# One-hot columns and the gate column as zero-stride stationary operands of TensorE, without widened copies

## What was changed

The stationary operand of the one-hot matmul is now read directly from `ohb`, one column with a stride of zero for 64 neurons. Such an operand holds one column only, so a matmul of 128 output partitions is split in two of 64. The transposes of the widened gate become matmuls of the gate column, read with a stride of zero, with the identity. GpSimd's widening copy, VectorE's two copies, their buffers and their semaphores are gone; a semaphore now follows the reciprocal that makes the gate.

```diff
@@ -212,7 +212,6 @@
         qT = room(J0, T).rearrange("p (j t) -> p j t", j=J0)
         v0 = room(TT, QKV0).rearrange("p (t n) -> p t n", t=TT)
         kT = room(J0, T)
-        ohx = kT.bitcast(bf16).rearrange("p (t c n) -> p t c n", t=TT, c=NCOL)
         kT = kT.rearrange("p (j t) -> p j t", j=J0)
         pr = room(2, 768)
         hidT, sqj = pr[:, 0:T], pr[:, T:T + D]
@@ -270,7 +269,7 @@
             return xpT[:, late[0] - n:late[0]]
 
         perm = spare(TT, CAP).rearrange("p (t c) -> p t c", t=TT)
-        permT, grep = (spare(TT, P).rearrange("p (t c) -> p t c", t=TT) for _ in range(2))
+        permT = spare(TT, P).rearrange("p (t c) -> p t c", t=TT)
         xselT = spare(DT, CAP).rearrange("p (t c) -> p t c", t=DT)
         fo, grow, junk = spare(D), spare(T), spare(D)
         xpT = xpT.rearrange("p (s k h q) -> p s k h q", s=2, k=2, h=4)
@@ -607,14 +606,15 @@
                         elif s.startswith("ffn0_m"):
                             c = int(s[6:])
                             if c == 0:
-                                pe.wait_ge(sig("onehot_wide"), 1)
+                                pe.wait_ge(sig("onehot_ready"), 1)
                             bk = ring.open(pe, f"m{c}")
                             for m in range(2):
                                 for t in range(TT):
-                                    cc = 2 * (2 * c + m)
-                                    lh = ohx[:, t, cc:cc + 2, :].rearrange("p c n -> p (c n)")
-                                    last = mm(bk[:, m * T + t * P:m * T + (t + 1) * P], lh, identb[:, :],
-                                              start=True, stop=True)
+                                    for i in range(2):
+                                        cc = 2 * (2 * c + m) + i
+                                        last = mm(bk[64 * i:64 * i + 64, m * T + t * P:m * T + (t + 1) * P],
+                                                  ohb[:, t, cc:cc + 1].to_broadcast([P, NNEU]), identb[:, :],
+                                                  start=True, stop=True)
                             last.then_inc(ring.full(f"m{c}"), 1)
                         elif s == "ffn0_out":
                             ring.taken(pe, "m3")
@@ -717,10 +717,11 @@
                             ring.taken(pe, "xO1")
                             tokens("y4", xoT, W["xwo"], DT)
                         elif s == "moe_rank":
-                            pe.wait_ge(sig("grep_ready"), 2)
+                            pe.wait_ge(sig("gate_ready"), 1)
                             bk = ring.open(pe, "grow")
                             for t in range(TT):
-                                last = pe.transpose(bk[:, t * P:(t + 1) * P], grep[:, t, :], ident[:, :])
+                                last = mm(bk[:, t * P:(t + 1) * P], gg[:, 3, t:t + 1].to_broadcast([P, P]), ident[:, :],
+                                          start=True, stop=True)
                             last.then_inc(ring.full("grow"), 1)
                         elif s == "moe_pick":
                             pe.wait_ge(sig("perm_ready"), 2)
@@ -1410,10 +1411,8 @@
                                 dve.wait_ge(sig("fz_ready"), t + 1)
                             dve.wait_ge(sig("fexp_ready"), 1)
                             link(TS(gg[:, 2, :], gg[:, 1, :], 1.0, None, ALU.add))
-                            link(dve.reciprocal(gg[:, 3, :], gg[:, 2, :]))
-                            for t in range(TT):
-                                dve.tensor_copy(grep[:, t, :], gg[:, 3, t:t + 1].to_broadcast([P, P]))\
-                                    .then_inc(sig("grep_ready"), 1)
+                            dve.reciprocal(gg[:, 3, :], gg[:, 2, :]).then_inc(sig("gate_ready"), 1)
+                            dve.wait_ge(sig("gate_ready"), 1)
                         elif s == "moe_rank":
 
                             ring.taken(dve, "grow")
@@ -1511,10 +1510,6 @@
                             pool.tensor_tensor(cF, x2[:, :, :],
                                                W["lnbr"][:, :].unsqueeze(1).to_broadcast([P, TT, D]), ALU.add)\
                                 .then_inc(sig("res_base"), 1)
-                            pool.wait_ge(sig("onehot_ready"), 1)
-                            pool.tensor_copy(ohx[:, :, :, :].rearrange("p t c n -> p (t c) n"),
-                                             ohb[:, :, :].rearrange("p t c -> p (t c)").unsqueeze(2)
-                                             .to_broadcast([P, TT * NCOL, NNEU])).then_inc(sig("onehot_wide"), 1)
                         elif s == "mamba_x":
                             if rest(steps):
                                 pool.wait_ge(sig("dA_ready"), rest(steps))
```

## The computation

```python
def _L0_ffn_ref(x, col_emb, gate_w1, gate_b1, gate_w2, gate_b2, W_cols, b_cols, proj_w, proj_b, ln_g, ln_b):
    ...
    logits = similarity + gate_values                      # 16 columns for each token
    _, top_idx = jax.lax.top_k(logits, 1)
    mask = jnp.sum(jax.nn.one_hot(top_idx, C), axis=-2)    # one column of the 16
    weights = mask * jax.nn.softmax(logits, axis=-1)
    cols = jax.nn.gelu(jnp.einsum('bsd,cdn->bscn', x, W_cols) + b_cols)   # 16 x 64 neurons
    cols = cols * weights[..., None]
    y = cols.reshape(Bq, Sq, -1) @ proj_w + proj_b + x
    ...

def _L1_ffn_ref(token_inputs, Wg, Wq, Wk, Wv, Wo):
    gate = jax.nn.sigmoid((token_inputs @ Wg)[..., 0])
    _, idx = jax.lax.top_k(gate, N // 2)                   # half of the tokens
    attn_in = jnp.take_along_axis(token_inputs, idx[..., None], axis=1)
    ...                                                    # attention of 16 heads among them -> o
    out = zeros.at[:, idx].set(o * gate_sel[..., None])

x = LN(x + attn(x)); x = LN(x + mlstm(x, ctx)); x = LN(x + L0_ffn(x))
x = LN(x + mamba(x)); x = LN(x + xattn(x, ctx)); x = LN(x + L1_ffn(x))
```

## Baseline

| what | before |
|---|---|
| median of the runs | 6281.26 us (6280.73 to 6282.14) |
| the profiled execution: time, span | 6280.03 us, 6278.3 us |
| mean granted TensorE clock | 0.852 |
| TensorE busy, matmul | 5297.7 us (84%) |
| TensorE busy, weight load | 3699.7 us (59%) |
| VectorE busy | 4743.7 us (76%) |
| ScalarE busy | 3819.5 us (61%) |
| GpSimd busy | 222.6 us (4%), 239 instructions |
| GpSimd's widening copy, line 1515 | 60.5 us in 32 |
| VectorE's copies of the gate, line 1415 | 64, median 224 ns |
| one-hot matmuls, line 616 | 512, median 314 ns |
| rank transposes, line 723 | 64, median 446 ns |

### One profiled run, no edit

One profiled execution on the slowest core, in us unless ns is written; L12 is line 12 of the kernel. 1 busy time (PEld: TensorE's weight loads), 2 busy tenths in 40 slices (PEclk: granted clock), 3 DMA queues, 4 the chain that ended last, 5 costly groups with the idle time before them and its releaser, 6 DMA issues. The chain is left out here.

```text
span 6278.3 us, 107209 instructions
## 1 busy us (share of the span) xinstructions
PE 5297.7 (84%) x40130; PEld 3699.7 (59%) x40130; DVE 4743.7 (76%) x7338; ACT 3819.5 (61%) x9223; POOL 222.6 (4%) x239
## 2 busy tenths in 40 slices
PE   5788888888888888888888888888888888888865
PEld 3556655666656566556566556566656566556543
DVE  2577787777787777787787787777787777777775
ACT  3466656666556666556666556666566666556653
POOL 0000000000000000000000000000000000000000
PEclk8689888889888889888888888898888888888877
DMA  2211212212212211212211112211112211112210
GB/s 66 58 49 50 55 34 58 60 46 55 54 35 56 61 46 48 56 40 56 61 46 48 50 45 56 60 47 48 48 48 56 61 47 48 48 48 56 60 45 7
DMA packets 150336, 316.72 MB, mean 50 GB/s; under 512 B 31008, under 2 KB 98744, under 8 KB 141648
## 3 DMA queue, kind: packets, MB, share of 16 engines
q1 hardware_dynamic: 149968, 310.84, 18.4%
HBM read 267.69 MB, written 42.99 MB: 49 GB/s over the span
## 5 line engine op out<-in xcount | busy, mean ns | idle before, releaser
L1345 DVE TENSOR_TENSOR_SCAN second<-second 128x1024 f32<-128x1024 f32 x512 | 1159.5, 2280 | 212.0 <-ACT second L1022 207.1
L1022 ACT ACTIVATE second<-second,anew 128x255 f32<-128x255 f32 x2048 | 861.0, 505 | 48.0 <-DVE second L1345 40.4
L1338 DVE TENSOR_TENSOR second<-second 128x1024 f32<-128x1024 f32 x512 | 612.3, 1217 | 98.9 <-PE ybank L652 65.5
L1351 DVE TENSOR_TENSOR second<-second 128x1024 f32<-128x1024 f32 x512 | 616.5, 1215 | 2.3
L1051 ACT ACTIVATE third<-bank,xnm 128x256 f32<-128x256 f32 x1024 | 394.5, 482 | 269.4 <-DVE xnm L1392 265.8
L652 PE MATMUL ybank<-second,sumi 128*32 128x256 f32 x4096 | 404.1, 482 | 157.2 <-DVE second L1360 119.4
L414 PE MATMUL bank<-ident,x 128*128 128x128 f32 x640 | 141.1, 373 | 358.1 <-SPq L399 245.4
L1392 DVE TENSOR_REDUCE xnm<-bank 128x4 f32<-128x1024 f32 x256 | 306.8, 1218 | 71.9 <-PE bank L687 71.9
L414 PEld LDWEIGHTS bank<-ident,x 128*128 128x128 f32 x640 | 100.4, 190 | 398.6 <-issue 256.4
L1181 DVE TENSOR_REDUCE nmx<-bank 128x2 f32<-128x512 f32 x256 | 175.7, 686 | 210.3 <-PE bank L463 207.7
L697 PE MATMUL bank<-ident,third 128*128 128x128 f32 x2048 | 315.4, 315 | 7.8 <-ACT third L1051 7.7
(11 more groups left out here) (289 smaller groups left out, 11627.3 us busy)
## 6 DMA issues: line engine op xcount, KB each, us to landing
second<-dt_rows SPq DMA_DIRECT2D x512, 128.0 KB, 3.0
second<-dx_rows SPq DMA_DIRECT2D x512, 128.0 KB, 3.5
first<-in_wproj SPq DMA_DIRECT2D x32, 1024.0 KB, 4.8
first<-in_wcols SPq DMA_DIRECT2D x32, 1024.0 KB, 5.4
second<-bc_rows SPq DMA_DIRECT2D x256, 128.0 KB, 3.0
dt_rows<-second SPq DMA_DIRECT2D x128, 128.0 KB, 2.4
dx_rows<-second SPq DMA_DIRECT2D x128, 128.0 KB, 2.4
x<-in_x SPq DMA_DIRECT2D x33, 256.0 KB, 2.8
```

The costliest lines, as they stand in the source:

```text
L1022: last = A(dA[k % 2][:, g, 1:T], dtR[ct % 2][:, g, 1:T], ACT.Exp, scale=anew[:, 4 * ct + g, ng:ng + 1])
L1338: TTn(hs[k % 2], dxR[ct % 2], brep[:, ng, :].unsqueeze(1).to_broadcast([P, 4, T]), ALU.mult).then_inc(sig("dBx_ready"), 1)
L1345: dve.tensor_tensor_scan(flat, dA[k % 2].rearrange("p g t -> p (g t)"), flat, 0.0, ALU.mult, ALU.add).then_inc(sig("scanned"), 1)
L1351: TTn(hs[k % 2], hs[k % 2], crep[:, u % NP, :].unsqueeze(1).to_broadcast([P, 4, T]), ALU.mult).then_inc(sig("hc_ready"), 1)
```

## A guess before measuring

It took TensorE's run from the rank to the gate product to bind the stages touched; 32 x (+0.1 - 0.1 + 0.05) - 2 us came to about zero, so 6279 us, range 6260 to 6310 us.

## Measured

New time over old: 1.0032, so close to no change.

The change makes the kernel slower: 6301.56 us (median of ten runs, 6290.09 to 6309.57) against 6281.07 us (ten runs, 6275.74 to 6287.35), ratio 1.0032, 95% interval 1.0022 to 1.0042. The profiled execution took 6294.75 us, span 6293.0 us; that of before took 6280.03 us. So the two traces hold 14.7 of the 20.5 us between the medians.

The account below looks back on a forecast made before the run.

Parts of the forecast that it names:

- the sum: Whole kernel: 32 x (+0.1 - 0.1 + 0.05) - 2 us, about zero, so 6279 us; within 0.2% had chance 0.53.
- +0.1 - 0.1 + 0.05: Each of 32 elements, in us: rank matmuls net +0.1, VectorE's saved time -0.1, issue and loads of narrow one-hot matmuls +0.05.
- Matmuls for transposes: Rank stage: two more TensorE instructions cost about 0.48 us, the start comes 0.36 us earlier, net roughly +0.1 us per element.
- The 64-wide halves overlap like the 32-wide ones: One-hot stage: 32 half-width matmuls writing different partitions overlap, so the stage stays at about 1.9 us.
- 0.05 us for issue and loads of the narrow matmuls: One-hot stage: an added 0.05 us per element for issuing and loading the half-width matmuls.
- GpSimd's copy is on the path once, 1.9 us: First element: TensorE waited 6.1 us for the widening copy; dropping it wins 1.9 us, once, counted as -2 us.
- A third of VectorE's 0.36 us comes back: Gate stage: VectorE's two dropped copies help only where VectorE binds; a third counted, -0.1 us per element.
- The strongest slower way: One-hot stage: 64-wide halves do not overlap, 1.1 us in each of 32 elements, 6316 us; slower by over 0.2%: 0.25.
- slow zero-stride loads: Loads with a stride of zero read slowly, ending in the same place as halves not overlapping, 6316 us.
- The faster way: Rank stage: matmuls cost no more than transposes, 32 x 0.4 us won, 6266 us; faster by over 0.2%: 0.22.

## Afterwards

### Why the prediction was wrong

It forecast 6279 us and no measurable change; the kernel takes 6301.56 us against 6281.07 us, 0.32% more. The range of 6260 to 6310 us held the time, the direction was missed.

**The main cause is TensorE's clock.** A pass of the loop, from one gate reciprocal to the next, takes 189.74 us on average after the change and 189.02 us before, 20.6 us over the 29 full passes of the two profiled executions. Within the kernel before, passes with the same instructions differ by 3.6 to 4.2 us, by which stretches run at 1.2 GHz and which at 2.4 GHz. Before, the column products of the sparse feed-forward, 3 to 10 us into the pass, ran at 1.2 GHz in ten of 29 passes, 3.5 us each; after the change in none. In their stead, stretches 50 to 54 and 85 to 88 us into the pass ran at 1.2 GHz in 20 passes instead of one, 2.8 us each. These slow passes account for about 13 of the 20.6 us. The other 7 us are work: passes without a slow stretch average 187.81 us instead of 187.56 us. Outside these passes the profiled execution is 5.9 us shorter, and it is itself 6.8 us faster than the median of the runs after the change, so how the runs without a trace divide their time is not shown.

**The step that failed is the sum.** It priced each part at the clock it had in the pass that was read, as if the other 180 us of the pass stood still: "+0.1 - 0.1 + 0.05" us in each of 32 elements. Which stretches of a pass run at which clock changes with edits of tenths of a microsecond, and a term for that was not in the sum at all. Runs show its size. The kernel before with nothing but float32 matmuls in place of the two transposes, 0.53 us more of TensorE in an element, took 6441.8 us, 160 us more: all 29 passes were slow in both places. The whole change with the transposes kept took 6241.6 us, 40 us less than before: no pass was slow in either. With only the one-hot matmuls read from zero-stride columns, whose stage takes 1.92 us for 1.91 us, the kernel took 20 us more; with only the gate's part, which has all the added TensorE work, 3.3 us more, with an interval that reaches zero. The local terms were too small as well, 0.05 us a pass for a measured 0.25 to 0.3 us, but that is the smaller part.

Point by point, the local terms:

- *Matmuls for transposes, +0.48 us, for a start 0.36 us earlier, net about +0.1 us.* Close. The next stage of TensorE starts 1.01 us after the first instruction of the rank stage instead of 0.48 us, the rank stage starts 0.40 us earlier, 0.22 instead of 0.62 us after the reciprocal, and the net is 0.13 us. With only this half of the change, VectorE's first one-hot product comes 0.15 us later.
- *The 64-wide halves overlap like the 32-wide ones.* Right, though the row it was read from (16 matmuls in 0.65 us) stood at 2.4 GHz and the one-hot stage at 1.2 GHz: 32 of them take 1.92 us, the 16 full ones took 1.91 us. The Trainium skill says so too (TensorEngine Tiling (Array Packing), Tiling Modes): different tiles can load and multiply in parallel.
- *0.05 us for issue and loads of the narrow matmuls.* Too small: VectorE's first product waits 0.75 us instead of 0.60 us, and starts 0.15 us later, since TensorE's weight loads pause for 0.33 us before the first 64-wide one, behind full-width transposes. The Trainium skill, in the same section, has a change of the tiling mode drain TensorE; the trace agrees with that.
- *GpSimd's copy is on the path once, 1.9 us.* Right: the wait in the first element fell from 6.1 to 4.2 us.
- *A third of VectorE's 0.36 us comes back.* Not seen. With both halves VectorE's first one-hot product comes 0.29 us later, 24.46 us after the reciprocal instead of 24.17 us, which is 0.15 us from either half and nothing back; the passes in which no stretch turned slow are 0.25 us longer.
- *The strongest slower way, halves that do not overlap, 6316 us.* It did not happen, though the median came within 15 us of it; nor did slow zero-stride loads, as the rank stage with transposes took 0.69 us from the widened copy and from the gate column alike.
- *The faster way, rank matmuls no dearer than transposes, 6266 us.* With transposes in their place the whole change took 6241.6 us, 40 us less than before where the prediction had 15: the direction fits, the size again is that of the slow passes.

**What stays open.** Why a given start of a pass sends one stretch or another to 1.2 GHz is not shown. Nor is it shown whether the float32 matmuls shift the pattern by their length or by their kind: put in place of transposes they cost 45, 60 and 160 us in three kernels that differ elsewhere, and 0.5 us more of transposes was not run. With one of the two transposes done twice (TensorE's run 0.21 us longer) the kernel took 6240.1 us, no more than without it, although I had expected at least 6255 us; more TensorE work at that place did not bring the slow stretches back. The Trainium skill (TensorE: Matmul & The Clock Gate, Part 1) has the activity monitor run freely, not in step with a kernel. That would go with what was seen, passes that settle on one length or a short cycle of lengths; no run here observed the monitor itself.

### What to carry to other kernels

In a long loop whose TensorE clock goes up and down, first sort the passes by length and by time at 1.2 GHz: a spread of 4 us between passes with the same instructions is the size of the error of any sum of local costs of tenths of a microsecond. Such a change should be measured together with neighbours that do the same in another form; here the same idea gives 6241.6 us with transposes and 6301.6 us with matmuls. A zero-stride stationary operand widened a column here with loads as fast as from a copy; the float32 transposes were better left transposes.

### What the runs showed of the hardware

- A zero-stride stationary operand loads as fast as a widened one: at 1.2 GHz the pair of transposes ran 0.69 us with either, the pair of float32 matmuls 1.22 us with either.
- A float32 128x128 matmul with the identity is two instructions and took twice a transpose of the same tile, which is one: at 1.2 GHz 1.01 against 0.48 us for a pair, from the first start to the next stage's.
- 64-wide bf16 matmuls that write different partitions took no extra time at 1.2 GHz (32 in 1.92 us, 16 full ones in 1.91 us), but the first load after full-width work came after a pause of 0.33 us, and VectorE's product 0.15 us later.
- Passes settle on one length or on a short cycle of lengths. With transposes, 29 of 29 passes took 187.69 to 187.78 us; taking 0.14 us of delay out at 24 us into each left them at 187.73 us on average. In the kernel with matmuls on the widened gate all took 194.4 to 194.6 us.
